# Attention steps reordered on VectorE and ScalarE, plain column sums for three heads, and one transpose instead of two for the experts' second token tile

## What was changed

In the head loop ScalarE casts the keys, makes the exponentials of head i-1, the high half of the probabilities of head i-2 (before: i-3), the next query, scales the first token tile of head i-1 (before: i-2), and splits the weight unit last. VectorE makes the low half of the keys, the maximum, normalises head i-2, makes the low half of the weight unit that ScalarE split a turn before, then the query's low half, the reciprocal of head i-1, and the low half of the probabilities of head i-2. The last three heads are neither normalised nor split: the two token tiles of the exponentials go as they are, in fp32, through TensorE with the reciprocals as weights. Raw buffers 2 and 3, whose units are split ahead of the loop, are reloaded first. In the output stage the split of a weight unit comes one head later. In the experts VectorE adds the two pairs of the second token tile, and `turn` transposes that tile once.

```diff
+    def raw_slot(self, u):
+        return u % self.RAWS if u < self.RAWS else (u + self.WHOLE) % self.RAWS
...
-            before = u - self.RAWS
+            before = u - self.RAWS if u >= 2 * self.RAWS else (u + self.WHOLE) % self.RAWS
...
+    SPLIT_SUMS = HEADS - 3
...
+        self.RW = sb("t_row_weights", [P, HEADS - self.SPLIT_SUMS, TT, HEADS])
...
             act.copy(self.KH[:, i % 2], PS[:, self.K[i % 2], 0:TP]).then_inc(self.kh, 1)
-            if i >= 3:
-                probability_high(i - 3)
+            if i:
+                probability(i - 1)
+            if 2 <= i < self.SPLIT_SUMS + 2:
+                probability_high(i - 2)
+            if i + 1 < HEADS:
+                query(i + 1)
+            if 1 <= i < self.SPLIT_SUMS + 1:
+                scale_first(i - 1)
             for u in self.split_at(i):
                 stream.high(act, u)
-            if i:
-                probability(i - 1)
-            if i + 1 < HEADS:
-                query(i + 1)
-            if i >= 2 and i < HEADS - 1:
-                scale_first(i - 2)
...
-            if HEADS + stream.SLOTS + h < U_UP:
-                stream.high(act, HEADS + stream.SLOTS + h)
+            if h and HEADS + stream.SLOTS + h <= U_UP:
+                stream.high(act, HEADS + stream.SLOTS + h - 1)
...
         def inverse(h):
             dve.wait_ge(self.exps, TT * (h + 1))
-            dve.reciprocal(self.RC[:, h % 3], self.RS[:, h % 3]).then_inc(self.inv, 1)
+            out = self.RC[:, h % 3] if h < self.SPLIT_SUMS else self.RW[:, h - self.SPLIT_SUMS, :, h]
+            dve.reciprocal(out, self.RS[:, h % 3]).then_inc(self.inv, 1)
...
             dve.tensor_tensor(self.KL[:, i % 2], PS[:, self.K[i % 2], 0:TP], self.KH[:, i % 2].bitcast(F32), ALU.subtract).then_inc(self.kl, 1)
-            if i >= 2:
-                inverse(i - 2)
             if i:
                 maximum(i - 1)
-            if i >= 3:
-                probability_low(i - 3)
+            if 2 <= i < self.SPLIT_SUMS + 2:
+                normalize(i - 2)
+            if i:
+                for u in self.split_at(i - 1):
+                    self.stream.low(dve, u)
             if i + 1 < self.stream.WHOLE:
                 self.root_queries(dve, i + 1)
             if i + 1 < HEADS:
                 query_low(i + 1)
-            for u in self.split_at(i):
-                self.stream.low(dve, u)
...
+            if i:
+                inverse(i - 1)
+            if 2 <= i < self.SPLIT_SUMS + 2:
+                probability_low(i - 2)
...
         def column_sums(h):
+            if h >= self.SPLIT_SUMS:
+                pe.wait_ge(self.inv, h + 1)
+                for t in range(TT):
+                    last = pe.matmul(PS[0:HEADS, self.CP, 0:TP], self.RW[:, h - self.SPLIT_SUMS, t], self.E[:, h % 3, t],
+                                     start=False, stop=h == HEADS - 1 and t == TT - 1)
+                last.then_inc(self.col_done, 1)
+                return
...
         column_sums(HEADS - 4)
-        values(1), values(2)
         column_sums(HEADS - 3)
+        values(1)
+        column_sums(HEADS - 2)
+        values(2)
+        column_sums(HEADS - 1)
         values(3)
-        column_sums(HEADS - 2)
-        column_sums(HEADS - 1)
...
         def turn(c):
             rg, r = c // self.RG, c % self.RG
-            pe.wait_ge(self.paired, TT * (rg + 1))
+            pe.wait_ge(self.paired, TT * rg + 1)
+            pe.wait_ge(self.summed, rg + 1)
...
-            for y in range(TT):
-                for n in range(KH // 2):
-                    last = pe.matmul(PS[:, self.G + c % 2, y * P:(y + 1) * P], self.V[:, (TT * rg + y) % self.VS, n, r], core.IDENT,
-                                     start=n == 0, stop=n == KH // 2 - 1, is_transpose=True)
+            for n in range(KH // 2):
+                pe.matmul(PS[:, self.G + c % 2, 0:P], self.V[:, TT * rg % self.VS, n, r], core.IDENT,
+                          start=n == 0, stop=n == KH // 2 - 1, is_transpose=True)
+            last = pe.transpose(PS[:, self.G + c % 2, P:2 * P], self.V[:, (TT * rg + 1) % self.VS, 0, r], core.IDENT)
...
+        def add_last(i):
+            v = self.V[:, i % self.VS]
+            dve.wait_ge(self.paired, i + 1)
+            if i == self.ITEMS - 1:
+                dve.wait_ge(self.extended, TT)
+            dve.tensor_tensor(v[:, 0], v[:, 0], v[:, 1], ALU.add).then_inc(self.summed, 1)
...
             keep_chosen(i, 1)
+            if i and i % 2 == 0:
+                add_last(i - 1)
...
             if i == self.ITEMS - 1:
                 add_pairs(i)
+                add_last(i)
```

More of the change, by code:

```diff
@@ L160, in load @@
                 sp.wait_ge(self.used, before + 1)
-        sp.dma_start(self.RAW[:, u % self.RAWS], self.source[u]).then_inc(self.loaded[u % self.RAWS], 16)
+        sp.dma_start(self.RAW[:, self.raw_slot(u)], self.source[u]).then_inc(self.loaded[self.raw_slot(u)], 16)
     def wait_loaded(self, eng, u):
-        eng.wait_ge(self.loaded[u % self.RAWS], 16 * (u // self.RAWS + 1))
+        eng.wait_ge(self.loaded[self.raw_slot(u)], 16 * (u // self.RAWS + 1))
     def high(self, act, u):
@@ L172, in high @@
             act.wait_ge(self.used, u - slots + 1)
-        act.copy(self.H[self.nth(u)[1]][:, :], self.RAW[:, u % self.RAWS]).then_inc(self.highs, 1)
+        act.copy(self.H[self.nth(u)[1]][:, :], self.RAW[:, self.raw_slot(u)]).then_inc(self.highs, 1)
     def low(self, pool, u):
@@ L177, in low @@
         pool.wait_ge(self.highs, n + 1)
-        pool.tensor_tensor(self.L[slot][:, :], self.RAW[:, u % self.RAWS], self.H[slot][:, :].bitcast(F32), ALU.subtract).then_inc(self.lows, 1)
+        pool.tensor_tensor(self.L[slot][:, :], self.RAW[:, self.raw_slot(u)], self.H[slot][:, :].bitcast(F32), ALU.subtract).then_inc(self.lows, 1)
     def raw(self, u, half, a):
-        return self.RAW[:, u % self.RAWS, half * D + a * P:half * D + (a + 1) * P]
+        return self.RAW[:, self.raw_slot(u), half * D + a * P:half * D + (a + 1) * P]
     def part(self, u, half, a):
@@ L677, in __init__ @@
         (self.set, self.sel, self.rooted, self.q_done, self.qh, self.ql, self.kh, self.kl, self.qm_high, self.qm, self.s_done, self.class_done, self.maxed,
-         self.exps, self.inv, self.scaled_act, self.scaled, self.p_ready, self.p_high, self.p_low, self.col_done, self.class_bias, self.class_exp, self.class_inv, self.sums, self.sums_h, self.sums_l, self.v_done, self.vs,
+         self.exps, self.inv, self.scaled_act, self.p_ready, self.p_high, self.p_low, self.col_done, self.class_bias, self.class_exp, self.class_inv, self.sums, self.sums_h, self.sums_l, self.v_done, self.vs,
          self.b_done, self.vt, self.v_high, self.v_low, self.out_done, self.added) = core.sems("t_",
-            "set sel rooted q_done qh ql kh kl qm_high qm s_done class_done maxed exps inv scaled_act scaled p_ready p_high p_low col_done "
+            "set sel rooted q_done qh ql kh kl qm_high qm s_done class_done maxed exps inv scaled_act p_ready p_high p_low col_done "
             "class_bias class_exp class_inv sums sums_h sums_l v_done vs b_done vt v_high v_low out_done added")
@@ L690, in gpsimd_set @@
         pool.memset(self.E[:, :, :, T:TP], 0.0).then_inc(self.set, 1)
+        pool.memset(self.RW[:, :, :, :], 0.0).then_inc(self.set, 1)
         pool.memset(self.CE[:, T:TP], 0.0).then_inc(self.set, 1)
-        pool.wait_ge(self.set, 7)
+        pool.wait_ge(self.set, 8)
         for h in range(HEADS):
@@ L763, in value_high @@
             act.copy(self.VH[:, h % 2], self.VT[:, h % 2]).then_inc(self.v_high, 1)
-        act.wait_ge(self.set, 8)
+        act.wait_ge(self.set, 9)
         query(0)
@@ L788, in scalar @@
         probability(HEADS - 1)
-        probability_high(HEADS - 3)
         value(1)
-        probability_high(HEADS - 2)
         act.wait_ge(self.class_bias, 1)
@@ L796, in scalar @@
                        accum_out=self.CM[r, 2:3]).then_inc(self.class_exp, 1)
-        probability_high(HEADS - 1)
         value(2)
@@ L832, in inverse @@
             dve.wait_ge(self.exps, TT * (h + 1))
-            dve.reciprocal(self.RC[:, h % 3], self.RS[:, h % 3]).then_inc(self.inv, 1)
[L835 to L838, removed]
+            out = self.RC[:, h % 3] if h < self.SPLIT_SUMS else self.RW[:, h - self.SPLIT_SUMS, :, h]
+            dve.reciprocal(out, self.RS[:, h % 3]).then_inc(self.inv, 1)
         def normalize(h):
             e = self.E[:, h % 3]
[L842 to L845, removed]
+            dve.wait_ge(self.scaled_act, h + 1)
             dve.scalar_tensor_tensor(e[:, 0], e[:, 1], self.RC[:, h % 3, 1:2], e[:, 0], ALU.mult, ALU.add).then_inc(self.p_ready, 1)
@@ L876, in vector @@
                 query_low(i + 1)
-            for u in self.split_at(i):
-                self.stream.low(dve, u)
[L879 to L884, removed]
+            if i:
+                inverse(i - 1)
+            if 2 <= i < self.SPLIT_SUMS + 2:
+                probability_low(i - 2)
```

(24 more changed lines are left out.)

## The program it belongs to

```python
# h: (8, 257, 512): an S4-style kernel per channel (256 tokens of 512), and a class token
def attn(x):                                  # 16 heads of 128
    q, k, v = split_heads(x @ w_qkv)
    probs = softmax(q @ k.T / sqrt(128))
    values = einsum('bhqk,bhkd->bhkd', probs, v)   # k on both sides: v[k] * (sum over q of probs[q, k])
    return values @ w_o
def ffn(x):                                   # 4096 experts = product keys, 4 heads, top 8
    s1, i1 = top_k(q1 @ keys[:, :, 0].T, 8); s2, i2 = top_k(q2 @ keys[:, :, 1].T, 8)
    final_scores, idx = top_k(all sums s1 + s2, 8)
    hidden = silu(x . e_down[idx]) * relu(final_scores)
    return sum over heads and k of hidden * e_up[idx]
h = h + attn(layernorm(h)); h = h + ffn(layernorm(h))
```

## Baseline

| what | before |
|---|---|
| measured median | 380.55 us |
| profiled execution, its time | 381.4 us |
| its span on the slowest core (core 2) | 378.8 us |
| spans of the eight cores | 371.8 to 378.8 us |
| granted TensorE clock, eight cores | 0.970 to 0.986 |
| TensorE matmul busy | 287.0 us, 76% |
| VectorE busy | 291.7 us, 77% |
| ScalarE busy | 244.3 us, 64% |
| head loop, values and output product | about 84 to 234 us |
| chunks of the experts | about 277 to 373 us |

### Profiler output for the unedited kernel

The page is one execution under the profiler, slowest core; times in us unless marked ns, Lnnn a source line. Parts: engine busy times, 40 slices in busy tenths (PEclk is TensorE's granted clock), DMA queues, the critical chain, the costliest instruction groups (busy, mean ns, idle before and its releaser), DMA issues.

```text
span 378.8 us, 7860 instructions; the slowest of 8 cores (371.8 to 378.8 us)
## 1 busy us (share of the span) xinstructions
PE 287.0 (76%) x2432; PEld 266.8 (70%) x2432; DVE 291.7 (77%) x624; ACT 244.3 (64%) x628; POOL 12.3 (3%) x36
## 2 busy tenths in 40 slices
PE   0122406695978798898679997999879999999975
PEld 0111305585967687797689887999869999998865
DVE  3999899485667877786556566778999988878973
ACT  0899994363677677774454643489848878769610
POOL 0000000400000000000000000000600000000000
PEclk9999999999799989999989999999989999999999
DMA  7100000009544344442145545000022446412301
GB/s 200 61 1 0 0 0 4 3 6 257 185 155 150 122 159 139 141 138 86 56 157 205 184 150 153 17 1 0 3 59 81 141 142 186 139 63 104 119 2 57
DMA packets 13255, 36.25 MB, mean 96 GB/s; under 512 B 1440, under 2 KB 2592, under 8 KB 13216
## 3 DMA queue, kind: packets, MB, share of 16 engines
q1 hardware_dynamic: 13216, 35.76, 29.5%
HBM read 35.23 MB, written 0.53 MB: 94 GB/s over the span
## 4 chain that ended last, share of the span: by engine, by line
PE 43%; ACT 21%; DVE 20%; issue 13%; DMA 1%; DVEq 1%; ACTq 0%
PE psum L94 25%; PE psum L1173 9%; ACT e_v L1253 5%; ACT m_z L483 4%; ACT m_angle L473 3%; PE psum L1192 3%; DVE e_v L1345 2%; ACT w_high L173 2%; DVE t_bias L828 2%; DVE d_low L217 2%; PE psum L525 2%; DVE t_exp L846 1%; DVE e_v L1350 1%; ACT d_high L213 1%; PE psum L555 1%
## 5 line engine op out<-in xcount | busy, mean ns | idle before, releaser
L1253 ACT ACTIVATE e_v<-e_second,e_first 128x128 f32<-128x128 f32 x224 | 68.7, 394 | 0.0
L1345 DVE SCALAR_TENSOR_TENSOR e_v<-e_v,e_tau 128x512 f32<-128x512 f32 x64 | 48.9, 782 | 9.7 <-ACT e_v L1253 8.8
L1173 PE MATMUL psum<-e_w,w_raw 128*128 128x258 f32 x224 | 54.6, 388 | 0.0
L94 PE MATMUL psum<-x_high,w_high 128*128 128x258 f32 x176 | 51.5, 292 | 0.1
L94 PE MATMUL psum<-x_low,w_high 128*128 128x258 f32 x176 | 51.1, 291 | 0.0
L94 PE MATMUL psum<-x_high,w_low 128*128 128x258 f32 x176 | 51.1, 290 | 0.0
L178 DVE TENSOR_TENSOR w_low<-w_raw,w_high 128x1024 fp32r<-128x1024 f32 x34 | 41.5, 1224 | 11.4 <-ACT w_high L173 11.4
L1173 PEld LDWEIGHTS psum<-e_w,w_raw 128*128 128x128 f32 x224 | 41.4, 195 | 5.0
L173 ACT CAST w_high<-w_raw 128x1024 fp32r<-128x1024 f32 x34 | 35.2, 1042 | 8.3 <-DMA w_raw<-weights 7.5
L94 PE MATMUL psum<-x_high,d_high 128*128 128x258 f32 x128 | 39.9, 312 | 0.0
L94 PE MATMUL psum<-x_low,d_high 128*128 128x258 f32 x128 | 36.2, 283 | 0.0
(11 more groups left out here) (239 smaller groups left out, 716.5 us busy)
## 6 DMA issues: line engine op xcount, KB each, us to landing
w_raw<-weights SPq DMA_DIRECT2D x50, 512.0 KB, 4.0
d_raw<-down_rows SPq DMA_DIRECT2D x32, 256.0 KB, 3.9
out<-tokens SPq DMA_DIRECT2D x4, 129.0 KB, 2.7
m_inputs<-mix SPq DMA_DIRECT2D x1, 259.0 KB, 3.3
e_keys<-keys SPq DMA_DIRECT2D x2, 128.0 KB, 4.9
constants<-consts SPq DMA_DIRECT2D x1, 96.5 KB, 3.0
```

The source lines that it names most:

```text
L94: last = pe.matmul(out, w, v, start=start and n == 1, stop=stop and n == 3 * len(terms))
L1173: last = pe.matmul(o, stream.raw(u, part, f), self.WF[:, c % self.WS], start=start, stop=stop)
L1253: made = act.activation(self.V[:, i % self.VS, h, r], self.S2[:, y * KH + h], ACT.Identity, bias=self.S1[:, y * KH + h, rg * self.RG + r:r ...
L1345: dve.scalar_tensor_tensor(a, a, self.TAU[:, y * KH + h:y * KH + h + 1], a, ALU.is_ge, ALU.mult).then_inc(self.kept, 1)
```

## Measured

The edit cost 1.2% of the run time.

The changed kernel takes 384.77 us (median of 4 runs, 383.89 to 385.72) against 380.54 us for the kernel before beside it: 1.0118 times as long, 95% interval 1.0076 to 1.0160, or 4.2 us slower. The forecast was 378.9 us, between 373.5 and 382.5. In some executions one die runs slower at a lower clock; ratios and intervals leave these out, medians do not.

The account below looks back on a forecast made before the run. The head loop was taken as bound by ScalarE and VectorE waiting for each other, not TensorE. With loop and start at even, 380.55 - 0.6 - 0.5 - 0.6 gave 378.9 us, between 373.5 and 382.5.

Parts of the forecast that it names:

- the loop was not TensorE's: Head loop: TensorE's 10.6 us wait should go; two handovers in series on ScalarE make 5.5 us a head against 5.1.
- the start gives back what the loop costs: Start of head loop: earlier second query cast and buffer reload return most of about 5 us; loop and start at even.
- the plain sums for three heads give 0.6 us: Behind the head loop: some 4.5 us of VectorE and ScalarE work saved, TensorE 1.9 us more; 0.6 us gained.
- the later split in the output stage gives 0.5 us: Output stage: the weight stream's splits move by one head, counted as 0.5 us gained.
- the experts' part gives 0.6 us: Experts: one transpose fewer in 18 chunks takes 2 us; VectorE's additions cost some back; net gain 0.6 us.
- The other side: Head loop and start: ScalarE's series costs its full 5 us, the start returns only 1 us; about 383 us; slower 0.28.
- 1.7 us as gained behind the loop: After the head loop: gains of 0.6 us (plain sums), 0.5 us (later splits) and 0.6 us (experts).

## Looking back

### Why the prediction was wrong

**The main cause.** The changed kernel is 4.2 us slower mainly because its order of steps in the head loop puts two waits in series on ScalarE, in every head: 0.95 us for the low half of the keys and the maximum, right behind the key cast, and 0.72 us for the low half of the next query and the reciprocal, right behind the query cast. A head takes 5.54 us where it took 5.07 us (two heads on core 4 before, 145.92 to 156.06 us). With the old order alone put back into the changed kernel the time was 381.35 us, 3.4 us less, and the loop 79.5 us instead of 84.5. With VectorE's reciprocal moved one place ahead of the query's low half, it was 377.69 us; with ScalarE's weight cast moved back ahead of the exponentials, 374.32 us. Each of these two moves took away the one wait it was aimed at (10.1 to 2.4 us, 11.5 to 1.7 us) and left the other. By stretches the mean core lost about 4.5 us: 3.1 us in the head loop; 0.6 us less to the sums of the attention and 0.2 us more in the output stage behind them; 2.4 us on the way to the experts' first weighing, of which a late load makes about 1.5; and 0.7 us less in the experts, which is the granted clock and not the change.

**That the loop was not TensorE's: right.** It was forecast that TensorE's 10.6 us of waiting for the low probabilities would go, and that two handovers in series would set the pace at 5.5 us a head. It went to 0.5 us, and the pace was 5.54 us. TensorE then waited 14.1 us for exponentials in the same stretch. The Trainium skill, "Trainium Architecture — The Big Picture", section "Inside one NeuronCore", says that the engines have instruction streams of their own and synchronize only through semaphores. The trace agrees: between the key cast of 147.44 us and the exponentials behind it ScalarE has nothing of its own to do, and waits 0.95 us for VectorE's two steps. With these two engines busy two thirds of the time (ScalarE 39.85 and VectorE 42.05 us between 100 and 160 us), it was the order of steps and not their sum that took the time.

**That the start gives back what the loop costs: this step failed.** The loop and its start were set at even: about 5 us over twelve heads, and about as much given back at the start, by casting the second query before the split of a weight unit that waited for its load, and by reloading raw buffers earlier. From key cast to key cast, on the mean core, the last twelve heads took 69.4 us instead of 64.7, 4.7 us more, as forecast. The first three took 14.5 us instead of 14.7, so the start gave back 0.2 us; another 1.4 us came from the last key low, which follows the last key cast sooner, and 3.1 us were left. With the old order put back and the earlier reloads kept the first three heads took 12.5 us on every core: the reloads gave 2.2 us, and the new order took 2.0 us of it back in these heads too. The size had been read from the slowest core alone. There ScalarE waited 3.6 us for weight loads at the start, and from the first key cast to the third 11.0 us went by (85.11 to 96.09 us on core 2); on core 4 it waited 0.5 us, and the same two heads took 8.7 us (82.70 to 91.36 us). After the change they take 9.2 us on all cores. So a core like the former gained 1.7 us in them and one like the latter lost 0.6. TensorE's wait for the first exponentials, 3.7 us on the slowest core, was 1.1 to 1.7 us on three others. Also, the time saved up to the second key cast (6.57 us behind the first before, 3.74 us after, on core 2) was counted as if it held, while the next head, already in the new order, took 5.5 us instead of 4.4.

**That the plain sums for three heads give 0.6 us: this failed too.** To the sums 8.4 us passed instead of 9.0, as forecast. But TensorE's product for the fourth value now stands behind the last column sums, and ScalarE, which copies that value before it casts the sums, waits 2.23 us for it. The low half of the sums follows them after 2.39 us instead of 1.07, so 1.3 us are lost behind the 0.6 us gained. The forecast says nothing of this order of calls. No run moved this product back alone.

**That the later split in the output stage gives 0.5 us: wrong in kind.** It moved time instead. With the old split put back the output stretch was 57.1 to 57.2 us on the cores at nearly full clock instead of 56.0, so the edit does give 1.2 us there, and makes good the delay behind the sums. But a weight load waits for the later split, the last down row's load stands behind it in the same queue and was issued at 230.20 us instead of 226.83, and ScalarE waited up to 4.6 us for it ahead of the second norm, which cost 1.5 us on the mean. That queue was not looked at. With the old split the kernel took 386.05 us, no less than with the new one, so the sum of the two is about nothing.

**That the experts' part gives 0.6 us: wrong in direction, by the stretches.** TensorE's chunk fell from 3.62 to 3.51 us as forecast where TensorE sets the pace. But from the first weighing to the last addition the changed kernel takes 97.0 to 97.3 us, and the kernel before takes 96.9 us on the two cores whose clock was full; with four transposes a chunk put back into the changed kernel it is 96.6 us on the three cores at full clock. Ahead of the first transpose VectorE does one addition more, 0.69 us, and with the part put back that way is 0.6 us shorter. So the part costs about 1 us. The gain of 0.11 us in each chunk is used up where VectorE sets the pace; the forecast counted 1.1 us of idle time there to cover three additions, and its own row shows 24.00 - 22.59 = 1.4 us. The total does not show this: with the part put back the kernel was 1.0100 times as long as before, with it 1.0118, intervals overlapping and the clocks unlike.

**The other side was named at 383 us.** That sentence held the mechanism that came true, the full series on ScalarE with a start that gives back little, and a slower kernel was given a chance of 0.28. The pace of 5.5 us was added up from steps that the trace shows, while the gain set against it came from one core's waits. The measured time lies 1.8 us above even this figure. It still counts 1.7 us as gained behind the loop, and they did not come.

### What to carry to other kernels

When steps of an in-order engine are reordered, follow one head or tile round the loop and ask of each step what it waits for and which work of its own stands there to cover the wait: a 1.03 us cast in the right place was worth 10.4 us of the kernel's time, a 0.17 us reciprocal in the right place 7.1 us. Read the gain at the start of a program on several cores, since loads reach them at different times (0.5 to 3.6 us of waiting in one execution); the pace of this loop could be read from one, with 64.4 to 65.0 us for its last twelve heads before. And where a load waits for a buffer, look at what stands behind it in the same queue: a step made later holds back loads that have nothing to do with it. Before a stretch is called faster, look at the granted clock in it: here 0.7 us on the mean core came from a few microseconds at the lower clock before, and not from the change.

### What the runs showed that was not expected

Before, the head loop varies between the cores, 79.5 to 83.1 us; after, all eight take 84.5 or 84.6 us, with the weight cast first 72.0 to 72.1. The spread lay in the first three heads, where ScalarE waited 0.5 to 3.6 us for weight loads, and went with the earlier reloads: with these and the old order the loop takes 79.3 to 79.8 us. The granted clock hardly matters in it. With the old order and the new buffers the loop took 79.3 us on core 6, with a granted clock of 0.81 between 100 and 160 us, and 79.5 us on core 4, at 0.97. In the new order it took 84.4 to 84.6 us on all cores of the kernel with four transposes put back, at 0.78 to 0.81, as on the changed kernel's, at 0.94 to 1.00.

In the experts it depends on the moment whether a few microseconds at the lower clock cost anything. In the kernels with the new addition a stretch with a clock of 0.66 to 0.74 between 85 and 90 us behind the first weighing made the last stretch 98.7 to 98.8 us instead of 97.0; a clock of 0.66 between 75 and 80 us left it at 97.0 to 97.5 us.

Over the whole loop each move shortened it by about the waiting that it took away. From 80 us on, on core 6, ScalarE waits 11.5 us for the reciprocal in the changed kernel and 2.4 us with the reciprocal moved, 9.1 us less, and the loop is 8.7 us shorter (84.5 to 75.8). It waits 14.5 us for the maximum and 1.7 us with the cast moved, 12.8 us less, and the loop is 12.5 us shorter (to 72.0).
